# Later issue of three first-layer weight blocks and of the second-layer weights in a DLRM tower

### What does this kernel compute?

```python
e = jnp.stack([tbl_0[ids[:, 0]], ..., tbl_25[ids[:, 25]]], axis=1)      # 2048 x 26 x 128
combined = jnp.concatenate([dense[:, None, :], e], axis=1)              # 27 features
interactions = jnp.einsum('bfd,bgd->bfg', combined, combined)
z = concatenate([dense, interactions[:, iu, ju]], axis=1)               # 351 pairs
h = jnp.concatenate([z, dense], axis=1)                                 # 607 columns
h = jnp.maximum(h @ W_top1 + b_top1, 0.0)                               # 512
h = jnp.maximum(h @ W_top2 + b_top2, 0.0)                               # 256
y = h @ W_top3
```

### What was edited?

Two waits of SyncE are changed. The three blocks of pair weights are issued when 9, 10 and 11 lookups are done, where it was 7, 8 and 9. The second-layer weights are issued when the Gram products of tile 0 are done, where it was 10 lookups.

```diff
@@ -274,9 +274,9 @@
             sp.dma_start(w1d[:, :, :], w1_dense).then_inc(w1d_in, 16)
             sp.dma_start(small_sb[:, :], small).then_inc(w1p_in, 16)
             for k in range(len(KCH)):
-                sp.wait_ge(looked, LOOKUPS - 5 + k)
+                sp.wait_ge(looked, LOOKUPS - 3 + k)
                 sp.dma_start(w1p[:, k, :], w1_pairs[:, k, :]).then_inc(w1p_in, 16)
-            sp.wait_ge(looked, LOOKUPS - 2)
+            sp.wait_ge(gram_done, 1)
             sp.dma_start(w2_sb[:, :, :], w2.rearrange("(c p) n -> p c n", p=128)).then_inc(w2_in, 16)
```

### What does the profiler show before the change?

One profiled execution on the slowest core, in us unless ns is written; L12 is line 12 of the kernel. 1 busy time (PEld: TensorE's weight loads), 2 busy tenths in 40 slices (PEclk: granted clock), 3 DMA queues, 4 the chain that ended last, 5 costly groups with the idle time before them and its releaser, 6 DMA issues.

```text
span 66.6 us, 2031 instructions; the slowest of 8 cores (62.9 to 66.6 us)
## 1 busy us (share of the span) xinstructions
PE 58.8 (88%) x864; PEld 52.0 (78%) x864; DVE 37.4 (56%) x86; ACT 31.4 (47%) x54; POOL 33.4 (50%) x36
## 2 busy tenths in 40 slices
PE   5996999999999999999999967839797986999970
PEld 5894879989969999979979947728695966698830
DVE  3319999819989999999999300006600300921220
ACT  0854493872959949939960730003217200513310
POOL 5088878838688808879888860655640000000000
PEclk9999999999999999999999999999999999999999
DMA  0469999999999967599999411021120000000000
GB/s 0 86 143 297 263 283 295 295 246 374 358 322 418 305 111 42 175 335 323 347 336 346 130 39 49 0 54 34 39 69 10 15 0 0 10 0 0 10 0 1
DMA packets 4483, 10.25 MB, mean 154 GB/s; under 512 B 1197, under 2 KB 1850, under 8 KB 4474
## 3 DMA queue, kind: packets, MB, share of 16 engines
q1 hardware_dynamic: 3288, 8.01, 37.4%
q0 software_dynamic: 896, 1.84, 11.6%
q10 hardware_dynamic: 290, 0.27, 2.2%
HBM read 10.12 MB, written 0.00 MB: 152 GB/s over the span
## 4 chain that ended last, share of the span: by engine, by line
PE 80%; issue 7%; DVE 6%; ACT 4%
PE l_ps L357 15%; PE work_ps L357 12%; PE l_ps L368 11%; PE gram_ps L391 9%; PE l_ps L422 6%; PE work_ps L368 5%; PE l_ps L450 4%; PE work_ps L377 4%; PE l_ps L435 3%; DVE turned L594 3%; PE l_ps L405 2%; DVE hot L578 2%; PE l_ps L377 2%; PE work_ps L435 2%; ACT emb L485 2%
## 5 line engine op out<-in xcount | busy, mean ns | idle before, releaser
L306 POOL DMA_INDIRECT rows<-table,gather_ids x28 | 32.5, 1160 | 14.9 <-issue 6.2
L578 DVE TENSOR_SCALAR hot<-lids 128x512 fp32r<-128x512 f32 x48 | 17.1, 427 | 2.0 <-ACT lids L466 2.0
L476 ACT ACTIVATE table_hl<-table 128x1024 fp32r<-128x1024 f32 (+2 forms) x12 | 11.8, 985 | 7.1 <-DMA table<-table 4.0
L584 DVE TENSOR_TENSOR table_hl<-table,table_hl 128x1024 fp32r<-128x1024 f32 (+2 forms) x12 | 13.1, 1115 | 2.2 <-issue 2.1
L357 PE MATMUL l_ps<-hot,table_hl 128*128 128x256 f32 x61 | 10.5, 308 | 0.0
L594 DVE STREAM_TRANSPOSE turned<-gram_ps 128x448 uint32<-128x448 uint32 (+1 forms) x4 | 2.4, 621 | 12.5 <-PE gram_ps L391 12.5
L357 PEld LDWEIGHTS l_ps<-hot,table_hl 128*128 128x128 f32 x61 | 8.4, 189 | 1.2 <-DVE hot L578 0.4
L391 PE MATMUL gram_ps<-emb 128*27 128x27 f32 x512 | 6.4, 193 | 3.1 <-issue 3.1
L391 PEld LDWEIGHTS gram_ps<-emb 128*27 128x27 f32 x512 | 5.5, 104 | 4.3 <-issue 3.6
L368 PE MATMUL l_ps<-hot,table_hl 128*128 128x256 f32 x61 | 8.5, 285 | 0.0
L368 PEld LDWEIGHTS l_ps<-hot,table_hl 128*128 128x128 f32 x61 | 7.7, 190 | 0.2
(11 more groups left out here) (56 smaller groups left out, 59.0 us busy)
## 6 DMA issues: line engine op xcount, KB each, us to landing
table<-table SPq DMA_DIRECT2D x11, 512.0 KB
w1p<-w_pairs SPq DMA_DIRECT2D x3, 256.0 KB
w1d<-w_dense SPq DMA_DIRECT2D x1, 512.0 KB
w_sb<-w SPq DMA_DIRECT2D x1, 512.0 KB
rows<-table,gather_ids POOLq DMA_INDIRECT x28, 2.5
table<-table ACTq DMA_DIRECT2D x1, 256.0 KB
table<-table SPq DMA_DIRECT2D x1, 256.0 KB
dense_sb<-dense_t SPq DMA_DIRECT2D x1, 128.0 KB
```

Source lines behind the costliest of these rows:

```text
L306: pool.indirect_dma_start(out=rows[:, t, g, :], out_offset=None, in_=tables[GATHERED[g]], in_offset=bass.IndirectOffsetOnAxis(ap=gather_id ...
L476: act.activation(table_hl[:, k % HALVES, 0, halved], table[:, k % TABLE_SLOTS, halved], ACT.Copy).then_inc(table_high, 1)
L578: dve.tensor_scalar(hot[:, s, c, 0:last - first, :], lids[:, first:last, :], float(c), None, ALU.is_equal) \
L584: dve.tensor_tensor(table_hl[:, k % HALVES, 1, halved], table[:, k % TABLE_SLOTS, halved], table_hl[:, k % HALVES, 0, halved].bitcast(fp32 ...
```

### How long did it take before?

| | before |
|---|---|
| median of 3 runs | 68.29 us (67.83 to 68.33) |
| profiled execution | 68.49 us |
| its span, slowest core (core 3) | 66.6 us |
| spans of the eight cores | 65.1, 65.8, 65.1, 66.6, 63.6, 62.9, 63.8, 64.9 us |
| TensorE busy | 58.8 us (88%) |
| VectorE / ScalarE / GpSimd busy | 37.4 / 31.4 / 33.4 us |
| HBM read | 10.12 MB |

### What did the forecast say?

It took the chain of waits to run through TensorE's lookups, despite full DMA engines, with late weight arrivals as the possible cost. Its sum was 68.3 - 0.1 + 0.2 = 68.4 us, range 67.3 to 69.5 us.

### Did it help?

Slower: a run takes 1.6% more time than it did.

The kernel became slower. With the change the median was 70.24 us (68.76 to 71.11, 4 runs) against 68.16 us before (67.83 to 68.33, 4 runs). The ratio is 1.016, with a 95% interval of 1.009 to 1.023; it leaves out two of the four executions (71.11 us, the profiled one, and 70.93 us), since their longer time and lower clock could be a slow state of the chip and not the change, so it is smaller than the ratio of the two medians, 1.031. Run again on another chip, the same kernel took 70.96 us (70.5 to 71.34, 4 runs) against 68.14 us (13 runs), 2.8 us more; even its fastest execution was 1.035 times that median.

What follows compares the result with a forecast made beforehand.

Steps and rivals of the forecast that it cites:

- moving bytes out of the lookups frees nothing that sets the end: From 26.65 us, during TensorE's lookups: TensorE is busy 4.99 of 5.00 us, so a gain of 0.0 us, at most 0.3.
- took 0.1 us off: The -0.1 us in the sum 68.3 - 0.1 + 0.2, though the lookup stretch was counted at 0.0 us, at most 0.3.
- way to a faster kernel: All eight cores' tables arrive sooner because fewer weights compete with them: 67.4 us; faster by over 1% at 0.25.
- the pair weights and w2 still arrive in time: Pair weights in at about 40 us, 7 us before use; w2 at 49.7 us, 3.2 us before use: 0.0 us each.
- the term of +0.2 us for w2 beside the gathers: After tile 0's Gram products: part of w2's 1.5 us falls on the last three gathers, mostly past by the last: +0.2 us.
- strongest way to a slower kernel: w2's whole 1.5 us delays tile 1's gathers, less about 0.3 us slack: 69.5 us; slower by over 1% at 0.26.

### Why was the prediction right and wrong?

The main cause of the measured outcome: w2's load and the last three gathers now leave together when tile 0's Gram products end, the gather that TensorE needs next takes 4.67 us (slowest core of the profiled execution) instead of about 3 us (3.2 and 3.1 us in the two cores that waited for it before), and TensorE waits 1.0 to 3.1 us for it in every core, where it waited at most 0.2 us before. With w2's wait alone changed the kernel took 70.42 against 67.82 us, ratio 1.029 (1.014 to 1.044), and had the same wait; with w2 held back further, until the second of the three gathers had landed, the wait was gone and the time 69.1 us.

Point by point:

- The prediction said 68.4 us, with no change above 1% as the likeliest case (0.49) and slower at 0.26. The ratio of 1.016 makes 69.2 us of the 68.16 us before (68.16 x 1.016), inside the range of 67.3 to 69.5 us, but it is the case that was held less likely. That it lies inside is in part luck: the median of all four runs, 70.24 us, lies outside, and so do all four on another chip (70.5 to 71.34 us).
- It said that moving bytes out of the lookups frees nothing that sets the end. That was right: the turn of rows that follows the last lookup starts at 36.7 us before and 36.8 us after (medians of the cores). Its sum still took 0.1 us off for this, after it had counted 0.0; no run shows that 0.1 us. The way to a faster kernel that it named, tables arriving sooner, did not show.
- It said that the pair weights and w2 still arrive in time. That was right for the changed kernel: no core waits for either. It counted about 4.3 us from w2's issue to its arrival; where TensorE did have to wait for w2, with w2 put behind the gathers, it was 3.7 to 5.1 us.
- It counted nothing for the pair weights passing beside the start of the Gram products. That nearly held in the change: TensorE's gaps in these products for which the profile names no wait sum to 1.4 and 1.85 us in its two profiled executions, against 1.6 us before. It does not hold by itself. With the pair weights late and w2 in its old place the kernel took 68.61 against 68.14 us, ratio 1.012 (1.006 to 1.018), and these gaps summed to 2.55 us.
- The step that failed is the term of +0.2 us for w2 beside the gathers. It looked at the last of the three gathers, issued 2.4 us after the first, by when most of w2 would have passed. (The wait of 0.58 us that it read for this last gather is that of a weight load of TensorE; the product behind it waited 0.37 us, and for ScalarE.) But TensorE needs the first of the three first, issued 0.24 to 0.25 us after w2, and it had almost no slack: before, two of the eight cores already waited 0.2 us for it. The median core lost 1.9 us there (5.08 against 3.15 us between two turns of rows), where the term had 0.2 us. The prediction named just this as its strongest way to a slower kernel, at 69.5 us, and gave it too little weight.
- What it did not have at all is TensorE's clock. During or soon after the wait, in three of the eight cores of the profiled execution, the granted clock fell to 0.50, the lower of the two levels of 1.2 and 2.4 GHz; twelve products took 2.76 us there and 1.50 us in a core that kept 2.4 GHz. From the end of the wait to the first product with w2 the five other cores took 4.07 or 4.08 us, these three 5.34, 6.43 and 6.44 us. So up to 2.4 us came on top of the wait, in whichever core it hit. It hardly hit the kernel before: 1 of 80 core executions (one core in one execution) had a mean clock under 0.99, against 8 of 24 with w2's wait alone changed, on the same chip.

By how much the kernel is slower is less certain than why: 1.1 us by the ratio, 2.1 us by the medians and 2.8 us on the second chip. The lowered clock seems to be a good part of it. In the twelve executions in which w2 left beside the gathers (eight of the changed kernel, four with w2's wait alone changed) the slowest core had a mean clock under 0.99 in eleven. Its span was 0 to 2.7 us longer than that of the slowest core that kept the clock, 1.45 us in the mean, and 0.8 us in the mean of the five executions from which the ratios 1.016 and 1.029 are taken. That is an estimate of what the clock adds to the kernel's time. No run takes the clock's part away cleanly. Products of zeros put into the wait brought the lowered clocks down to 4 of 24, but the kernel still took 70.46 us; in that run a gap in tile 1's Gram products was 1.3 to 1.8 us long in every core, where the changed kernel had 0.3 to 0.9 us.

Why the gather is held up by more than half its time although GpSimd issues it on a queue of its own: the trace shows the DMA engines full (share 0.94 and 1.18) for the two microseconds in which both were under way. The Trainium skill ("DMA: Bandwidth & Descriptors", section "Queues, rings and completion order") says that all queues share the same 16 engines, which take turns between them, and that the count which reports a transfer is written only after every earlier write of that engine, across its queues. By that rule a small gather beside a large load would end about when the load does. The trace fits this: the rows were usable at 49.7 us, after the end of the engines' full stretch at 48 us. It does not show when w2 itself was in, and no run here tells the turns from the order of writes.

For the clock, the Trainium skill ("TensorE: Matmul & The Clock Gate", section "Part 1: The HAM clock gate") says that a throttled clock is the default and activity releases it. The trace agrees in the slowest core: TensorE did nothing from 48 to 49 us and was granted 0.50 from 49 to 53 us. But five other cores were idle for 1.0 to 1.9 us in the same place and kept 1.00.

### What carries over to other kernels?

Before moving a transfer to "when there is room", look at what else is released by the event that you tie it to: here w2 and three gathers hung on the same count, and the one that was needed at once came late. Put a load where it is both far from its use and away from small transfers that somebody waits for; w2 beside the gathers cost 1.0 to 3.1 us of wait, and w2 behind them was itself late by 0.4 to 1.8 us in seven cores. And when a queue issues in order, delaying one load delays all that follow, so an experiment that moves one of them has to check where the others went.

### What did the runs show of the hardware that was not expected?

- A wait of TensorE can cost more than its length. After waits of 1.8, 1.8 and 3.1 us the granted clock was 0.50 for some microseconds in three cores; after waits of 1.0 to 1.9 us in five other cores it stayed at 1.00. With w2's wait alone changed it fell in four cores, after waits of 1.0, 2.0, 2.1 and 2.4 us, and stayed in four, after waits of 1.4, 1.6, 1.7 and 1.9 us. So equal waits ended differently, and a longer one was not always the one that cost the clock.
- Large loads beside the start of the many small Gram products went with gaps of TensorE for which the profile names no wait: 3.27 us in one core when the pair weights were late and w2 was issued behind them, at 35.22 us, where the longest before was 1.5 us. Behind that gap the granted clock was 0.50 as well. The Trainium skill ("Runtime: NRT & Kernel Launch", section "Instruction fetch mechanics") says that an engine's instructions are refilled in blocks by DMA; that these refills were held up by the loads would fit, and is argued, not shown.
